# Second expert layer of six of 32 hidden-tile pairs from 16-bit high parts and remainders

## The edit

For the pairs (0,7), (1,5), (1,7), (2,5), (2,7) and (3,5), the second layer is computed from 16-bit operands: high part of the weights times high part of the hidden values, high part times remainder, and remainder times high part. VectorE copies both tiles of such a pair to 16 bits and subtracts for the remainder of the first; GpSimd subtracts for the second. There is one buffer for the split pair. GpSimd splits the weights once. TensorE waits for both remainders ahead of such a pair. The other 26 pairs stay in 32 bits. The two buffers lie in tables of the attention stage that are no longer read.

```diff
--- before.py
+++ after.py
@@ -109,6 +109,8 @@
         KA = sb("KA", [128, COLS], F16)
         KB = sb("KB", [128, COLS], F16)
 
+        hid16 = KA[:, 0:4 * SEQ].rearrange("p (o g n) -> p o g n", o=2, g=2)
+        w16 = KB[:, 0:2 * HT * D].rearrange("p (g t d) -> p g t d", g=2, d=D)
         hid_more = [t[:, 0:4 * SEQ].bitcast(F32).rearrange("p (r n) -> p r n", r=2) for t in (QA, QB)]
         qtab_sb = sb("qtab_sb", [128, SEQ + B])
         qhi = sb("qhi", [128, SEQ + B], F16)
@@ -282,6 +284,11 @@
         w_ready = sem("w_ready")
         wT_done = sem("wT_done")
         wT_copied = sem("wT_copied")
+        w16_hi = sem("w16_hi")
+        w16_lo = sem("w16_lo")
+        hid_hi = sem("hid_hi")
+        hid_lo0 = sem("hid_lo0")
+        hid_lo1 = sem("hid_lo1")
         hid_done = sem("hid_done")
         gelu_done = sem("gelu_done")
         first_done = sem("first_done")
@@ -367,6 +374,11 @@
 
             r = (x + 4) % HID_RING
             return hid_first[:, r, :] if r < 4 else hid_more[r // 2 - 2][:, r % 2, :]
+
+        IN_PARTS = ((0, 7), (1, 5), (1, 7), (2, 5), (2, 7), (3, 5))
+
+        def parts_before(b, u):
+            return IN_PARTS.index((b, u))
 
         def outputs_of(x):
 
@@ -1119,6 +1131,18 @@
             gate_weights(0)
             norm_variance(N2 + 1, 128, TILES)
 
+
+            def split_hidden(b, u):
+
+                n = parts_before(b, u)
+                if n:
+
+                    dve.wait_ge(pair_done, IN_PARTS[n - 1][0] * PAIRS + IN_PARTS[n - 1][1] // 2 + 1)
+                for o in range(2):
+                    dve.wait_ge(gelu_done, b * HT + 2 * u + o + 1)
+                    nc.vector.tensor_copy(hid16[:, o, 0, :], hid(2 * u + o)).then_inc(hid_hi, 1)
+                dve.wait_ge(hid_hi, 2 * n + 1)
+                nc.vector.tensor_tensor(hid16[:, 0, 1, :], hid(2 * u), hid16[:, 0, 0, :], ALU.subtract).then_inc(hid_lo0, 1)
 
             def split_sum(b):
 
@@ -1217,6 +1241,8 @@
                     beside(b, u)
                     if u == 1 and 0 < b < B - 1:
                         split_sum(b - 1)
+                    if (b, u) in IN_PARTS:
+                        split_hidden(b, u)
 
 
             p = PAIRS - 1
@@ -1356,16 +1382,35 @@
                 nc.gpsimd.tensor_tensor(esum, esum, eterm, ALU.add).then_inc(sum_ready, 1)
 
             rstd(N2 + 2, 128, TILES)
+            def split_weights():
+
+                pool.wait_ge(cq_scored, 1)
+                pool.wait_ge(ffn_w_landed, 80)
+                nc.gpsimd.tensor_copy(w16[:, 0, :, :], w2_sb[:, :, :]).then_inc(w16_hi, 1)
+                pool.wait_ge(w16_hi, 1)
+                nc.gpsimd.tensor_tensor(w16[:, 1, :, :], w2_sb[:, :, :], w16[:, 0, :, :], ALU.subtract).then_inc(w16_lo, 1)
+
+            def split_hidden(b, u):
+
+                pool.wait_ge(hid_hi, 2 * parts_before(b, u) + 2)
+                nc.gpsimd.tensor_tensor(hid16[:, 1, 1, :], hid(2 * u + 1), hid16[:, 1, 0, :], ALU.subtract).then_inc(hid_lo1, 1)
+
             add_term(0, 1)
             gate_power(1)
+            split_weights()
             add_term(0, 2)
+            split_hidden(0, 7)
             for b in range(1, B):
                 add_term(b - 1, PAIRS - 1)
                 gate_power(b + 1)
                 if b == 1:
                     rstd(N2 + 3, 128, TILES + 1)
                 for p in range(1, PAIRS - 1):
+                    if p == 2:
+                        split_hidden(b, 5)
                     add_term(b, p)
+                if b < B - 1:
+                    split_hidden(b, 7)
 
 
         @block.tensor
@@ -1799,6 +1844,10 @@
 
 
                 pe.wait_ge(gelu_done, b * HT + 2 * u + 2)
+                if (b, u) in IN_PARTS:
+                    pe.wait_ge(w16_lo, 1)
+                    pe.wait_ge(hid_lo0, parts_before(b, u) + 1)
+                    pe.wait_ge(hid_lo1, parts_before(b, u) + 1)
                 if b == u == 0:
 
                     pe.wait_ge(acc_free, B + 1)
@@ -1806,7 +1855,12 @@
                     if u % 2 == 0 and not b == u == 0:
 
                         pe.wait_ge(term_ready, 2 * (b * PAIRS + u // 2 - 1) + k + 1)
-                    for o in range(2):
+                    terms = ((0, 0), (0, 1), (1, 0)) if (b, u) in IN_PARTS else ()
+                    for g, (w, h) in enumerate(terms):
+                        for o in range(2):
+                            last = nc.tensor.matmul(ps[64 * o:64 * o + 64, 4 + k, :], w16[:, w, tile_at(2 * u + o), :], hid16[:, o, h, 512 * k:512 * k + 512],
+                                                    start=False, stop=(g == 2))
+                    for o in range(0 if terms else 2):
                         x = 2 * u + o
                         last = nc.tensor.matmul(ps[64 * o:64 * o + 64, 4 + k, :], w2_sb[:, tile_at(x), :], hid(x)[:, 512 * k:512 * k + 512],
                                                 start=(u % 2 == 0), stop=(u % 2 == 1))
```

## The computation

```python
# h: (4, 1025, 64) tokens, from a patch embedding of x with a class token ahead
h = h + attention(layernorm(h))            # 4 sequences of 1025 tokens, one head of 64
n = layernorm(h).reshape(-1, 64)
logits = n @ Wg + bg                       # 8 experts
top_w, top_i = top_k(logits, 2)
w_dense = sum(one_hot(top_i, 8) * softmax(top_w)[..., None], axis=1)
out = 0
for e in range(8):
    g = gelu(n @ W1[e] + b1[e])            # 64 -> 256, exact GELU
    out = out + w_dense[:, e:e + 1] * (g @ W2[e] + b2[e])   # 256 -> 64: the layer that is changed
h = h + out.reshape(h.shape)
```

## The kernel as it stood

| quantity | value |
|---|---|
| median of 3 runs | 300.49 us (300.41 to 300.78) |
| the profiled execution | 300.31 us, span 298.5 us |
| TensorE matmul busy | 268.5 us (90%) |
| VectorE busy | 192.3 us (64%) |
| ScalarE busy | 190.6 us (64%) |
| GpSimd busy | 125.8 us (42%) |
| second layer matmuls (L1811), TensorE | 256 instructions, mean 603 ns in the largest group |
| chain of waits, TensorE's share | 65% |

### Its profile

One profiled execution on the slowest core, in us unless ns is written; L12 is line 12 of the kernel. 1 busy time (PEld: TensorE's weight loads), 2 busy tenths in 40 slices (PEclk: granted clock), 3 DMA queues, 4 the chain that ended last, 5 costly groups with the idle time before them and its releaser, 6 DMA issues.

```text
span 298.5 us, 6117 instructions
## 1 busy us (share of the span) xinstructions
PE 268.5 (90%) x2509; PEld 126.3 (42%) x2509; DVE 192.3 (64%) x361; ACT 190.6 (64%) x222; POOL 125.8 (42%) x89
## 2 busy tenths in 40 slices
PE   0899999998778698897989999999999999999975
PEld 0754425255454465564766323323233323242425
DVE  2274587957898687777879658677752665291153
ACT  1123716479666877779986886777677567667610
POOL 1003420786998683983912223530732022340330
PEclk9999999999999999999999999999999999999995
DMA  7999992001000100000000000001000000001001
GB/s 169 273 338 347 252 166 42 18 11 30 0 2 1 37 2 0 2 2 3 2 2 2 0 3 0 0 2 36 2 0 0 25 13 0 2 3 35 0 2 35
DMA packets 18263, 13.90 MB, mean 47 GB/s; under 512 B 7836, under 2 KB 17438, under 8 KB 18236
## 3 DMA queue, kind: packets, MB, share of 16 engines
q1 hardware_dynamic: 13588, 9.06, 13.0%
q10 hardware_dynamic: 4648, 4.46, 5.4%
HBM read 11.68 MB, written 1.05 MB: 43 GB/s over the span
## 4 chain that ended last, share of the span: by engine, by line
PE 65%; ACT 9%; DVE 7%; POOL 6%; DMA 5%; issue 5%; SPq 2%; POOLq 0%; DVEq 0%; ACTq 0%
PE ps L1811 19%; PE ps L1791 10%; PE ps L1793 5%; DMA xs<-x_dram 5%; PE ps L1582 5%; PE ps L1386 4%; POOL xs L1324 4%; PE ps L1601 3%; PE ps L1821 3%; ACT xs L633 3%; ACT xs L650 3%; PE ps L1553 2%; DVE mpart L948 1%; PE ps L1608 1%; PE ps L1416 1%
## 5 line engine op out<-in xcount | busy, mean ns | idle before, releaser
L1324 POOL TENSOR_TENSOR xs<-xs 128x1024 f16<-128x1024 f32 x24 | 52.8, 2214 | 19.4 <-ACT xs L650 19.2
L1356 POOL TENSOR_TENSOR xs<-xs 128x1024 f32<-128x1024 f32 x11 | 26.1, 2369 | 52.4 <-DVE xs L1166 52.4
L708 ACT ACTIVATE xs<-ps,b_sb 128x1024 f32<-128x1024 f32 x32 | 33.9, 1110 | 17.1 <-PE ps L1794 17.1
L1166 DVE TENSOR_TENSOR xs<-ps,xs 128x512 f32<-128x512 f32 x30 | 19.3, 684 | 30.6 <-PE ps L1811 22.2
L633 ACT ACTIVATE xs<-ps 128x1024 f16<-128x1024 f32 x32 | 33.4, 1042 | 8.1 <-PE ps L1582 7.8
L948 DVE TENSOR_REDUCE mpart<-ps 128x1 f32<-128x512 f32 x48 | 31.3, 689 | 6.8 <-PE ps L1553 6.8
L1791 PE MATMUL ps<-FA,WA 128*128 128x512 f16 x128 | 33.3, 381 | 1.9 <-ACT xs L650 1.5
L1386 PE MATMUL ps<-xs,G 128*64 128x512 f32 (+1 forms) x160 | 32.9, 542 | 1.2 <-DVE G L773 0.9
L650 ACT ACTIVATE xs<-ps 128x1024 f32<-128x1024 f32 x32 | 33.3, 1041 | 0.8 <-POOL xs L1324 0.8
L1811 PE MATMUL ps<-xs,w_sb 128*64 128x512 f32 x128 | 30.8, 603 | 0.5 <-DVE xs L1166 0.5
L1331 POOL TENSOR_TENSOR csum<-euler,csum 128x8 f32<-128x8 f32 (+1 forms) x5 | 7.6, 1529 | 39.1 <-DVE csum L1034 39.1
(11 more groups left out here) (234 smaller groups left out, 549.1 us busy)
## 6 DMA issues: line engine op xcount, KB each, us to landing
xs<-x_dram ACTq DMA_DIRECT2D x3, 1024.0 KB, 16.6
xs<-x_dram SPq DMA_DIRECT2D x3, 1024.0 KB, 19.0
w1f<-w_dram SPq DMA_DIRECT2D x2, 512.0 KB, 16.2
out_dram<-h_tok SPq DMA_DIRECT2D x3, 256.0 KB
wf_sb<-wf_dram SPq DMA_DIRECT2D x1, 630.0 KB
xs<-x_dram SPq DMA_DIRECT2D x1, 576.0 KB, 9.2
xs<-x_dram ACTq DMA_DIRECT2D x1, 576.0 KB, 10.6
KA<-ktab_dram SPq DMA_DIRECT2D x4, 128.0 KB, 12.0
```

The source lines that it names most:

```text
L708: nc.scalar.activation(hid(x), banks(2 * (x % 2), 2), ACT.Gelu, bias=b1_sb[:, n:n + 1], scale=1.0 / WSCALE).then_inc(gelu_done, 1)
L1324: nc.gpsimd.tensor_tensor(Plo[:, t % PART_RING, :], P32[:, t % P_RING, :], Phi[:, t % PART_RING, :], ALU.subtract).then_inc(plo_done, 1)
L1356: nc.gpsimd.tensor_tensor(esum, esum, eterm, ALU.add).then_inc(sum_ready, 1)
```

## A guess before measuring

The prediction took TensorE to bound the expert stage. Stalls of 20.5 us, less 2.7 us saved by the 16-bit pairs, gave about 17 us of loss, a little less for overlap: 316 us, range 307 to 322.

## Measured

Run time went up by 7.7%.

The changed kernel takes 324.05 us (323.66 to 324.70 in five runs), the kernel before 300.41 us on the same chip: a ratio of 1.0765, with a 95% interval of 1.0736 to 1.0793. It is 23.6 us slower. The forecast was 316 us, 307 to 322: the direction was right, the size was about 8 us too small, and the time lies outside the range.

The account below looks back on a forecast made before the run.

Parts of the forecast that it names:

- TensorE stalls for late pairs: Expert stage: TensorE, in program order, waits for six split pairs that aren't ready; stalls of 0.5 to 6.5 us, together 20.5 us.
- The time of one split: VectorE's copies and subtraction, then GpSimd's subtraction, added up: 1.4 + 1.2 + 2.4 = 5.0 us after VectorE gets there.
- The gates are held by GpSimd's work on the weights: Ahead of pair (0,7): gate steps wait in turn for two more GpSimd operations; 5 to 8 us, say 6.5.
- A 16-bit pair takes 1.4 us, so six save 2.7 us: TensorE, second layer: twelve half-width 16-bit matmuls take 1.4 us against 1.87 us in 32 bits; 0.45 us saved per pair.
- the engines might overlap: Expert stage: the summed loss of about 17 us comes out a little less where the engines overlap.
- The other side, splits that are never waited for, 297.8 us: Expert stage: subtractions run during other engines' waits, TensorE never stalls for them, leaving the 2.7 us gain; faster given 0.04.

## Looking back

### Why the direction was right and the size too small

The main cause: TensorE, which bounds the expert stage and works in program order, waits 16.2 us for the halves that VectorE and GpSimd split, and 2.9 us for gate steps that GpSimd's splitting of the weights holds up, 19.1 us together. With the waits for the halves taken away (the six pairs then ran on old data) and all the splitting still done, the kernel took 302.69 us instead of 324.05, against 300.79 before. A second cause, which the prediction lacked, is TensorE's clock after these waits; it is worth about 5 us. A pair (b,u) below is the u-th of the eight pairs of hidden tiles of sequence b.

- **TensorE stalls for late pairs: right, and close in size.** The forecast summed the stalls to 20.5 us; the trace has 19.1. By pairs, forecast and measured: (0,7) 6.5 and 6.2 us, (1,5) 6 and 5.8, (1,7) 2 and 1.8, (2,5) 3.5 and 3.7, (2,7) 2 and 1.0, (3,5) 0.5 and 0.7. For (1,5) the forecast's own moments, wanted at 217.9 and ready at 224.5, give 6.6 us and not 6. The 1.0 us for (2,7) is that short only because TensorE came late, at half clock: with the clock held at 1.00 by filling the waits it stood there for 2.5 us. What made this possible was to put VectorE's place in its own program order (it reaches pair (1,5) only behind the gate steps and a normalisation) beside the moment at which TensorE wants the pair.
- **The time of one split: right within half a microsecond.** The forecast was 5.0 us from VectorE's arrival to the ready pair, with the two subtractions one after the other; measured were 4.55 us at pair (1,5). GpSimd's subtraction lasted 3.03 us where it started 0.16 us after VectorE's of 1.22 us, when 1.06 us of that was left, and the same operation on the weights 2.13 us, where it started first; then a VectorE step of 128x64 that came 0.04 us behind it lasted 2.18 us. The Trainium skill, page "SBUF — State Buffer", section "Who interferes with whom", says that a VectorE instruction with two SBUF inputs contends with a GpSimd instruction that reads SBUF. The trace agrees: 3.03 less 2.13 is 0.90 us, near the 1.06 us that were left of VectorE's instruction.
- **The gates are held by GpSimd's work on the weights: right.** TensorE waited 2.90 us for the gate steps; with the weights split earlier, while GpSimd was idle, it waited 0.83 us, and the kernel took 321.40 us instead of 324.05.
- **A 16-bit pair takes 1.4 us, so six save 2.7 us: this is the step that failed.** The 1.4 us are right at full clock: 1.41 us in the trace after the three short stalls. After the three long ones the pair took 2.70 us, longer than the 1.87 us of the 32-bit pair, because the granted clock had fallen to 0.50 while TensorE was idle. The prediction had priced the stalls and then the work behind them at the speed that TensorE had ahead of them. So the six pairs together took 12.3 us (3 x 1.41 and 3 x 2.70), 1.1 us more than six 32-bit pairs, where the forecast had them save 2.7. The three slow pairs cost 3.9 us more than at full clock and the matmuls behind them 2.7 us, 6.6 us together. With the same waits filled by matmuls that add zero, the clock stayed at 1.00, the pairs took 1.42 us, and the kernel took 318.47 us, which lies inside the forecast range. Of the 6.2 us between the spans of these two traces, 5.0 us lie in the expert stage and 1.2 us ahead of it, at a dip of the clock in the attention stage that the filling doesn't reach; of the 6.6 us, 1.9 us would have been spent in the waits for pairs (1,7) and (2,7) anyway. The forecast had also taken about 2 us off its own sum, from 17.8 us to 15.5, because the engines might overlap; with the stalls filled, the expert stage took 17.5 us longer than in the kernel before, close to the full sum. Those 17.5 us, the 5.0 us of the clock and the 1.8 us by which the stage began later make up the 24.3 us between the profiled executions before and after. The Trainium skill, page "TensorE: Matmul & The Clock Gate", section "What's actually happening", says that the default state of the clock is throttled and that activity releases it; the trace agrees, with 0.50 late in the stalls and 1.00 again behind the work that followed them.
- **The other side, splits that are never waited for, 297.8 us: didn't happen.** Even where TensorE didn't wait for any split, the kernel took 302.69 us, since the splitting holds gates and terms: with all pairs in 32 bits and the splits computed beside them, it took 304.80 us, and TensorE waited 2.90 us for the gates there too.

What stays open: the first second-layer matmul of the profiled execution came 1.8 us later than before, behind stages that the change leaves alone. 1.3 us of it arose between 91 and 103 us, where the clock fell to 0.50 (102 to 104 us) and was 1.00 in the kernel before. With the splits computed and not used, the trace has the same dip and came 1.5 us later; the other three traces of changed kernels have none and came 0.6 to 0.8 us later. No run tells whether the change has a part in that.

### What to carry to other kernels

Before work is moved from the engine that sets the pace to others, put the time at which those others can start, from their own program order, beside the time at which the result is wanted; a saving of 0.46 us for each unit is lost to the first stall. Where a long stall of TensorE enters the sum, price what follows it at half clock too, until the rows show the clock restored, less what a later wait would take anyway. Compare two traces stage by stage: of the 6.2 us that filling the waits seemed to give back, 1.2 us lay in a stage that it doesn't touch. A busy share of 42% or 64% of the helping engines says nothing about whether they are free at that moment.

### What the runs showed of the hardware that was not expected

The clock doesn't follow the length of a wait alone. An idle wait of 2.90 us ahead of the gate transposes brought the clock to 0.50 in the changed kernel, and one of the same length in the kernel without waits for the splits left it at 1.00 (each read in the matmuls behind the wait). The wait of pair (2,5), 3.70 us in the changed kernel and 3.69 us with the weights split earlier, lowered the clock in the first and not in the second. This may be why the runs spread over 3.5 us with the weights split earlier and over 0.5 us with the stalls filled; that link wasn't tested.

Matmuls of zero weights into a sum that is being held keep TensorE at full clock: 1.00 in every window read around the stalls.
